# Spreading a 256-byte row over the partitions with a matmul among the warm-ups, in a two-layer mixture-of-experts kernel

**Trace summary.** One profiled execution on the slowest core, in us unless ns is written; L12 is line 12 of the kernel. 1 busy time (PEld: TensorE's weight loads), 2 busy tenths in 40 slices (PEclk: granted clock), 3 DMA queues, 4 the chain that ended last, 5 costly groups with the idle time before them and its releaser, 6 DMA issues.

```text
span 126.6 us, 2829 instructions
## 1 busy us (share of the span) xinstructions
PE 122.0 (96%) x1007; PEld 118.9 (94%) x1007; DVE 90.3 (71%) x178; ACT 100.3 (79%) x187; POOL 87.1 (69%) x76
## 2 busy tenths in 40 slices
PE   4989999999999999999999999999999999999991
PEld 3658999999999999999999999999999999999991
DVE  3536895997729974698639974698639975758591
ACT  4459999998679977998779977998769965985660
POOL 0004999999977995699587995699566971597000
PEclk9999999999999999999999999999999999999999
DMA  2599998486496029700792029400690010001001
GB/s 90 160 293 361 427 418 340 115 290 221 108 348 219 0 42 341 286 0 0 229 336 104 0 65 311 170 0 0 195 344 6 3 45 2 0 0 41 5 0 41
DMA packets 5790, 18.85 MB, mean 149 GB/s; under 512 B 784, under 2 KB 1808, under 8 KB 5776
## 3 DMA queue, kind: packets, MB, share of 16 engines
q1 hardware_dynamic: 5632, 18.41, 42.1%
q10 hardware_dynamic: 144, 0.26, 0.6%
HBM read 17.62 MB, written 1.05 MB: 147 GB/s over the span
## 4 chain that ended last, share of the span: by engine, by line
PE 91%; DMA 4%; DVE 1%; ACT 1%; SPq 1%; issue 1%; ACTq 0%
PE up_ps L738 11%; PE up_ps L742 11%; PE up_ps L739 11%; PE gate_ps L742 10%; PE gate_ps L739 10%; PE gate_ps L738 10%; PE out_ps L742 9%; PE out_ps L738 9%; PE out_ps L739 9%; DMA w_raw<-w 3%; PE up_ps L761 2%; DMA route_sb<-cond 1%; PE out_ps L780 1%; PE gate_ps L770 1%; PE up_ps L780 1%; ACT silu L454 1%
## 5 line engine op out<-in xcount | busy, mean ns | idle before, releaser
L345 POOL TENSOR_TENSOR w_lo<-w_raw,w_hi 128x512 fp32r<-128x512 f32 (+1 forms) x31 | 56.4, 1843 | 10.4 <-ACT w_hi L446 10.2
L659 DVE SCALAR_TENSOR_TENSOR up_ps<-gelu_h,mix,up_ps 128x512 f32<-128x512 f32 x31 | 23.4, 753 | 23.4 <-PE up_ps L742 22.4
L475 ACT ACTIVATE gelu_h<-gate_ps 128x512 f32<-128x512 f32 (+1 forms) x49 | 28.8, 590 | 10.4 <-PE gate_ps L742 10.1
L738 PE MATMUL up_ps<-x_hi,w_hi 128*128 128x256 f32 x107 | 29.6, 277 | 0.0
L739 PE MATMUL gate_ps<-x_hi,w_lo 128*128 128x256 f32 x107 | 29.5, 276 | 0.0
L742 PE MATMUL gate_ps<-x_lo,w_hi 128*128 128x256 f32 x107 | 29.5, 276 | 0.0
L738 PE MATMUL gate_ps<-x_hi,w_hi 128*128 128x256 f32 x107 | 29.5, 276 | 0.0
L739 PE MATMUL up_ps<-x_hi,w_lo 128*128 128x256 f32 x107 | 29.5, 276 | 0.0
L742 PE MATMUL up_ps<-x_lo,w_hi 128*128 128x256 f32 x107 | 29.5, 276 | 0.0
L675 DVE TENSOR_TENSOR h_lo<-up_ps,h_hi 128x512 fp32r<-128x512 f32 x42 | 28.7, 684 | 0.1
L446 ACT CAST w_hi<-w_raw 128x512 fp32r<-128x512 f32 (+1 forms) x31 | 26.0, 841 | 2.1 <-PE out_ps L742 2.1
(11 more groups left out here) (102 smaller groups left out, 198.5 us busy)
## 6 DMA issues: line engine op xcount, KB each, us to landing
w_raw<-w SPq DMA_DIRECT2D x15, 768.0 KB, 5.9
w_raw<-w SPq DMA_DIRECT2D x8, 386.5 KB, 5.8
out_t<-x SPq DMA_DIRECT2D x8, 128.0 KB, 4.5
w_raw<-shared SPq DMA_DIRECT2D x3, 256.0 KB, 4.9
w_raw<-w SPq DMA_DIRECT2D x1, 512.0 KB, 6.4
x<-x_t SPq DMA_DIRECT2D x1, 512.0 KB, 7.9
x<-x_t ACTq DMA_DIRECT2D x1, 256.0 KB, 2.7
w_raw<-w SPq DMA_DIRECT2D x1, 256.0 KB, 5.0
```

What stands on the lines that cost most here:

```text
L345: nc.gpsimd.tensor_tensor(w1_lo[k][:, lo:hi], w1_raw[k][odd][:, lo:hi], w1_hi[k][:, lo:hi].bitcast(F32), ALU.subtract).then_inc(w1_split[k ...
L475: nc.scalar.activation(gelu_h[s % H_RING][:, cols], gate1_ps[s % GATE_RING][:, cols], ACT.Gelu_apprx_tanh).then_inc(gelu_done, 1)
L659: ins = nc.vector.scalar_tensor_tensor(h_at(s, parts)[:, cols], gelu_h[r][:, cols], mix[:, bass.ds(b * TOP_K + k - 1, 1)], up, ALU.mult, A ...
L738: nc.tensor.matmul(out, w_hi, m_hi, start=start, stop=False)
```

**Starting point.**

| | us |
|---|---|
| median of 3 executions | 128.36 (128.16 to 128.46) |
| the profiled execution, its own time | 128.47 |
| its span in the trace | 126.6 |
| TensorE busy | 122.0 (96% of the span) |
| VectorE busy | 90.3 (71%) |
| ScalarE busy | 100.3 (79%) |
| GpSimd busy | 87.1 (69%) |
| TensorE on the chain of work that ended last | 91% of the span |

**Reference program.**

```python
# layer 0: the expert of the highest score
expert = argmax(cond_8, axis=-1)
up = einsum('bsd,bhd->bsh', x, W_up[expert]) + b_up[expert]
gate = einsum('bsd,bhd->bsh', x, W_gate[expert]) + b_gate[expert]
x = x + einsum('bsh,bdh->bsd', silu(up) * gate, W_down[expert]) + b_down[expert]
# layer 1: two experts, weighted by the normalised top-2 softmax, and a shared MLP
rw = softmax(cond_8); w, sel = top_k(rw, 2); w = w / w.sum(-1)
x = x + sum_k w[k] * mlp(x, gate[sel_k], up[sel_k], down[sel_k]) + mlp(x, shared)
# mlp(x, g, u, d) = (gelu(x g) * (x u)) d
```

**Change tried.**

`cond_sb` and its broadcast transfer go. `cond` comes as one row of 64 values on partition 0, by a transfer at the same place of SyncE's queue. After two of the eleven warm-ups TensorE waits for it and multiplies a column of ones with it in fp32, which puts the row on all 128 partitions of a PSUM bank that nothing uses yet (`gate1_ps[1]`); nine warm-ups follow. VectorE waits for this matmul and takes its maxima from PSUM.

```diff
-WARM = 11
+WARM_BEFORE, WARM = 2, 9
...
-        cond_sb = sb("cond_sb", [P, B, E])
+        cond_row = sb("cond_row", [1, B * E])
...
+        cond_ps = gate1_ps[1]
...
+        cond_spread = sem("cond_spread")
...
-            sp.dma_start(cond_sb[:, :, :].rearrange("p b e -> p (b e)"),
-                         cond.partition_broadcast(P)).then_inc(cond_loaded, 16)
+            sp.dma_start(cond_row[:, :], cond.rearrange("(o n) -> o n", o=1)).then_inc(cond_loaded, 16)
...
-            dve.wait_ge(cond_loaded, 16)
+            dve.wait_ge(cond_spread, 1)
             for b in range(B - 1):
-                nc.vector.max(top_v[:, b, :], cond_sb[:, b, :])
-            step(nc.vector.max(top_v[:, B - 1, :], cond_sb[:, B - 1, :]))
+                nc.vector.max(top_v[:, b, :], cond_ps[:, b * E:(b + 1) * E])
+            step(nc.vector.max(top_v[:, B - 1, :], cond_ps[:, (B - 1) * E:B * E]))
...
+            def spread_cond():
+
+                pe.wait_ge(cond_loaded, 16)
+                nc.tensor.matmul(cond_ps[:, 0:B * E], nc.const_aps.tensor(1.0, (1, P), F32), cond_row[:, :],
+                                 start=True, stop=True).then_inc(cond_spread, 1)
+
+            keep_warm(WARM_BEFORE)
+            spread_cond()
             keep_warm(WARM)
```

**Effect.** Run time went up by 0.86%.

The changed kernel takes 129.38 us (median of 7 executions, 128.73 to 130.03) beside 128.26 us of the kernel before (7, 128.12 to 128.64): ratio 1.0086, 95% interval [1.0066, 1.0106]. It is slower by 1.1 us, and its executions spread over 1.3 us instead of 0.5.

A forecast was written before the change was run, and what follows sets the result against it. TensorE's start was taken to bound the kernel: warm-ups ending 0.3 to 0.8 us later, less 0.1 of slack, with half possibly returned by the clock or up to 1 us lost. Forecast 128.7 us, range 128.25 to 129.4.

The forecast's parts named there:

- Routing is off the path: First 7 us: the routing that reads cond isn't on the chain of waits, so earlier maxima (then at 4.04) buy slack alone.
- by a microsecond: VectorE's eight maxima, at 4.04 us before the change, were taken to come forward by this much.
- A late start is handed on: TensorE is busy for 100 of 100 us from 20 to 120 us, so a late start reaches the end.
- No slack ahead of the real work: Warm-ups fill 1.62 to 6.68 us, just when the weights land: about 0.1 us of slack at most before TensorE's real matmuls.
- The wait for the row: After two warm-ups, at about 2.5 us, TensorE waits 0.1 to 0.5 us for the row of cond.
- latest landing, 3.1: The row, issued at 1.20 us, was to land between 2.55 and 3.1, judged from the small route load and the broadcast.
- The price of the small matmul: Between TensorE's warm-ups, the row's matmul with its weight load was to take 0.2 to 0.3 us, by estimate.
- the forecast's own sum: Wait plus small matmul make TensorE's warm-ups end 0.3 to 0.8 us later, at 7.0 to 7.4 in place of 6.68.
- The clock's rise: Real matmuls speed up near 7.4 us, from some 0.56 to 0.21 apart; a pause delaying this may cost up to 1 us.
- half of the slip comes back: If TensorE's clock rises at the same moment despite the shift, less real work runs slowly, leaving about 0.2 us of loss.

**Why the prediction had the direction right and the size too small.**

The forecast was 128.7 us, 0.3 above the 128.36 known then; measured was 129.38 beside 128.26, 1.1 above. Main cause: the one-row matmul in the middle of TensorE's warm-ups. Put alone into the kernel before, behind two warm-ups, with the broadcast kept, no wait and nothing read from PSUM, it took 129.23 us beside 128.12 (ratio 1.0057 [1.0027, 1.0088]); the whole change took 129.38 beside 128.26 (1.0086 [1.0066, 1.0106]). By the ratios that is 0.7 us of 1.1; the intervals overlap, so a smaller share of the row's wait or the reads from PSUM isn't ruled out. A matmul of the same 64 columns in fp32, but of all 128 rows and on zeros, took 128.24 beside 128.12 (0.9999 [0.9977, 1.0022]) behind six warm-ups; with the row's one-row matmul in that place, and no wait, it was 129.42 beside 128.29 (1.0076 [1.0039, 1.0112]).

Point by point:

- **Routing is off the path: right.** The forecast was that earlier maxima buy only slack. They came 0.16 us earlier (3.88 for 4.04), `mix` 0.12 earlier, and the first silu still waited for TensorE. The forecast's "by a microsecond" was too much: the row landed at 3.12, and its matmul and the reads behind it used up the rest.
- **A late start is handed on: right.** TensorE has no idle time from 20 to 120 us in either trace, 100.00 of 100 us. The time of the profiled execution was 119.06 us more than the start of layer 0's first product before and 119.04 after.
- **No slack ahead of the real work: wrong.** The forecast took the modelled end of the last warm-up, 6.68, for the moment when TensorE is free. The next matmul can start 0.43 us after the last start of 6.05, at 6.48, and the real work started at 6.82: slack of 0.34 us. Two runs bear it out: a twelfth warm-up cost 0.16 us (128.45 for 128.29, within the noise), and a pause behind two warm-ups that made the stream slip by 0.64 cost 0.14 (128.43, within the noise too).
- **The wait for the row: right in kind, its upper bound too low.** 0.1 to 0.5 us forecast; TensorE's idle time ahead of the row's matmul was 0.32 us in one trace and 0.62 in another, as the row landed at 3.12 and 3.42. The forecast's latest landing, 3.1, doesn't follow from the broadcast's 2.8 us, which from an issue at 1.20 gives 4.0. But the wait isn't the main cause: with six warm-ups ahead of the row's matmul it was gone, and the kernel still took 129.42.
- **The price of the small matmul, 0.2 to 0.3 us: this step failed.** The forecast took this term from no row. In a trace with the matmul alone behind two warm-ups the next warm-up started 0.75 us late (3.38 for 2.63) and the last one 0.91 late (6.96 for 6.05). Its weight load starts only at 2.77, where the next full-size matmul could have started at 2.64, and the next full-size load waits in the same way; the second warm-up behind it follows after 0.59 us and not 0.43. In the changed kernel, with the wait, the last warm-up started 1.30 us late (7.35 for 6.05), where the forecast's own sum was 0.3 to 0.8 (which from 6.68 gives 7.0 to 7.5, not 7.4). The Trainium skill, "TensorE: Matmul & The Clock Gate", section "LDWEIGHTS (loading the stationary operand)", says that a weight load's time goes by its columns and not by its rows. The trace agrees: 0.28 to 0.33 us for one row and 0.29 to 0.33 for 128, before the clock's rise. What is lost is the overlap, not a longer load.
- **The clock's rise: the forecast named it with the wrong trigger, and it is most likely the rest of the loss.** The forecast let a later rise come from the pause, at up to 1 us, and put its number where half of the slip comes back. Its upper end of 129.4 rests on that pause, which alone cost 0.14 us, within the noise; that it reaches the measured time is partly luck. The slow matmuls cost 0.21 us more each (0.43 apart and not 0.215). With the one-row matmul alone behind two warm-ups the real ones were slow until 8.3 us, with the row's behind six until 8.7, in the kernel before until 7.6. In the first of these traces the later rise costs nothing beyond the late start: the first real matmul is 0.57 late (7.39 for 6.82) and the next product too (9.98 for 9.41), as the kernel before had slow ones as well. In the second, 0.56 of late start became 0.75 at the product (10.16 for 9.41), 0.19 for the clock. That it costs more in other executions is concluded from their times. With full-size warm-ups throughout, two more of them cost nothing measurable (128.61 for 128.46, ratio 0.9997 [0.9978, 1.0015]), although at the low clock they make the real work start 0.51 us late by estimate (6.48 and 0.85 more, for 6.82), and none of 12 executions was above 129 us. With the one-row matmul alone behind two warm-ups, and 0.57 of late start, 8 of 12 were, at a ratio of 1.0057 [1.0027, 1.0088]. So the late start alone doesn't make the loss.

The rise varies from one execution to the next in every variant: without a one-row matmul it lay near 7.6, 7.3, 7.3, 5.4, 5.0 and 4.7 us in six traces, with one near 4.6, 7.4, 7.6, 8.3 and 8.7. That is much of the spread of the times: the changed kernel's median of 129.38 puts its first product near 10.3 by estimate (less 119.05), and its profiled execution had it at 9.69. The Trainium skill, same page, section "What's actually happening", calls the activity window free-running and says that the point of the rise varies with it. The spread of the rise among traces agrees with that in kind. The Trainium skill gives half a microsecond either way there; here the rises of the six kernels without a one-row matmul lay 2.9 us apart, and the measurement decides. An execution above 130 us was never the profiled one; that it has all of its first real matmuls at 1.2 GHz is an estimate from the spacing, not shown.

What stays open: whether it is the single row, its values, or the 0.75 us without a full-size matmul that makes the late rise more likely. The full-row matmul on zeros left only 0.29 us without a full-size one, and so doesn't tell these apart. Idling for 0.68 us in its place gave 4 of 12 executions above 129 and a ratio of 1.0011 [0.998, 1.0041], which decides nothing. How much of the 1.1 us is late start and how much late clock can't be split exactly either, as only one execution of each kernel has a trace. Leaving two warm-ups out behind the row's matmul gave back 0.4 us (128.98), half of the 0.85 taken away, which is what it gives back where the real matmuls then run at the low clock; by the same half, the late start of the changed kernel (1.30 us less the slack of 0.34) is worth some 0.5 us where the clock is still low, an estimate that the runs' overlapping intervals don't secure.

**What to carry to other kernels.**

Read TensorE's free moment from the distance of matmul starts, not from the modelled end of the last one: here that is the difference between no slack and 0.34 us. A matmul that uses one row of the array isn't small change in a stream of full-size ones: it cost 0.91 us of the stream, and most of its executions were slower than a late start of that size explains, where a 64-column one on all rows (and on zeros) cost nothing measurable. Where TensorE's start bounds the kernel, replace a transfer by a matmul only if something waits for that transfer; here nothing did. And where the clock's rise falls near the start of the real work, compare distributions: the fastest execution of the changed kernel hid most of the loss.

**What the runs showed of the hardware.**

- The granted clock read 1.00 in all stretches although matmuls of one shape were 0.43 us apart before the rise and 0.215 or 0.23 after it. The clock's level has to be read from the distances.
- Weight loads of full-size matmuls run under the full-size matmul ahead (a load at 3.92 under a matmul of 3.91); a one-row load doesn't (the load at 2.77 after the matmul of 2.21, no load for 0.65 us), nor does the full-size load behind it. After such a break, as after idle, the first two full-size matmuls start 0.59 us apart and not 0.43.
- A transfer of one 256-byte row took 1.92 us to land in one trace and 2.22 in another, more than the 1.34 of the 8 x 8 load of the same 256 bytes in the kernel before, and less than the 2.8 of the broadcast.
- In four of the eleven traces the product matmuls between 13 and 19 us lay 0.118 us apart instead of 0.113: with the one-row matmul alone behind two and behind six warm-ups, with idle time in its place, and with thirteen plain warm-ups. In the first three that made the end 0.3 us later; in the fourth the wait of 0.5 for VectorE came on top. What brings it on wasn't found, and whether some executions of the changed kernel had it isn't known.
